# Times-V heads on four column strips, and three dummy matmuls per batch left out, in a decoder layer

### What is the reference?

```python
q = _layernorm(q, qn_w, qn_b)          # per head
k = _layernorm(k, kn_w, kn_b)
q = _apply_rope(q) * scale
attn = jnp.einsum('bhqd,bhkd->bhqk', q, k)
attn = jax.nn.softmax(attn, axis=-1)
o = jnp.einsum('bhqk,bhkd->bhqd', attn, v)
o = o.transpose(0, 2, 1, 3).reshape(b, s1, c)
return o @ out_w.T + out_b
```

### Which lines change?

```diff
@@ max_T(b)
                 if b >= 1:
                     pe.wait_ge(s_negm, b)
-                if b >= AHEAD:
-                    keep_clock(3)
                 nc.tensor.transpose(ps[0:H, 7, 0:P], M[:, b % RING, :], K["ident"]).then_inc(s_mT, 1)
@@ times_v(u)
                 for j in range(4):
                     c = (b * H + 2 * (4 * half + j) + par) * (HD + 1)
-                    last = mm(ps[TILE * (u % 4):TILE * (u % 4 + 1), 5 + b % 2, j * P:(j + 1) * P], VA[:, c:c + TILE],
+                    last = mm(ps[TILE * j:TILE * (j + 1), 5 + b % 2, (u % 4) * P:(u % 4 + 1) * P], VA[:, c:c + TILE],
                               EXPS[:, u % 4, j * P:(j + 1) * P], start=True, stop=True)
                 last.then_inc(s_pv, 1)
@@ attention_rows(b)
-                tt(blk(KP, b).rearrange("p (h d) -> p h d", d=HD), o[:, :, 0:HD],
-                   RD[:, b, :][:, :, None].to_broadcast([P, H, HD]), ALU.mult).then_inc(s_on, 1)
+                tt(blk(KP, b).rearrange("p (j r d) -> p r j d", j=4, r=4), o[:, :, 0:HD].rearrange("p (r j) d -> p r j d", r=4),
+                   RD[:, b, :].rearrange("p (r j) -> p r j", r=4)[:, :, :, None].to_broadcast([P, 4, 4, HD]), ALU.mult).then_inc(s_on, 1)
```

### Where does the old version spend its time?

How to read it: one execution, slowest core, us unless ns; L and a number is a source line. 1 busy time by engine, 2 the same in 40 slices (tenths; PEclk the granted TensorE clock), 3 DMA queues, 4 the chain that set the end, 5 groups by cost and what they waited for, 6 DMA issues and landing times.

```text
span 384.3 us, 7465 instructions
## 1 busy us (share of the span) xinstructions
PE 309.6 (81%) x2521; PEld 251.1 (65%) x2521; DVE 186.3 (48%) x660; ACT 155.6 (40%) x365; POOL 95.2 (25%) x126
## 2 busy tenths in 40 slices
PE   1899774997995679999999999992108899999990
PEld 0688663544764347677777777772107799999990
DVE  5542558403144564544666575446600266566560
ACT  2232153376684065455444444441102634434330
POOL 2000037023051231300340400302500234434432
PEclk9999997599899689999999999999556999999996
DMA  8600027018977734160153000000269000000000
GB/s 228 208 2 1 2 82 157 7 39 210 172 247 147 201 90 78 43 124 3 29 145 51 30 2 3 31 1 17 80 134 271 2 14 20 14 16 18 3 17 13
DMA packets 30530, 28.36 MB, mean 74 GB/s; under 512 B 2829, under 2 KB 27024, under 8 KB 30498
## 3 DMA queue, kind: packets, MB, share of 16 engines
q1 hardware_dynamic: 28884, 25.24, 27.9%
q0 software_dynamic: 1328, 2.66, 2.1%
q10 hardware_dynamic: 288, 0.07, 0.1%
HBM read 17.85 MB, written 10.37 MB: 73 GB/s over the span
## 4 chain that ended last, share of the span: by engine, by line
PE 71%; DVE 7%; DMA 6%; ACT 6%; issue 5%; POOL 3%; SPq 0%; POOLq 0%; DVEq 0%; ACTq 0%
PE ps L671 15%; PE ps L789 9%; PE ps L798 9%; PE ps L393 5%; PE ps L649 5%; PE ps L385 3%; PE ps L556 3%; PE ps L687 2%; PE ps L416 2%; DMA QPK<-q_packed_scratch 2%; PE ps L457 2%; DVE N L1032 2%; POOL sorted_scratch L1394 1%; PE ps L471 1%; PE ps L777 1%
## 5 line engine op out<-in xcount | busy, mean ns | idle before, releaser
L671 PE MATMUL ps<-CTX,VA 128*32 128x128 f32 x512 | 67.3, 276 | 0.0
L1137 DVE TENSOR_REDUCE M<-ps 128x4 f32<-128x512 f32 x64 | 43.6, 690 | 44.6 <-PE ps L614 44.0
L671 PEld LDWEIGHTS ps<-CTX,VA 128*32 128x32 f32 x512 | 50.4, 110 | 6.6 <-issue 0.2
L964 ACT ACTIVATE CTX<-ps 128x512 f32<-128x512 f32 x64 | 38.0, 598 | 38.9 <-PE ps L649 38.2
L1005 ACT ACTIVATE KPK<-ps,EB 128x128 f32<-128x128 f32 x80 | 24.6, 359 | 41.7 <-PE ps L789 41.7
L789 PE MATMUL ps<-QPK,EW 128*128 x320 | 39.1, 276 | 0.8 <-ACT QPK L990 0.8
L798 PE MATMUL ps<-EW,KPK 128*128 128x128 f32 x320 | 39.7, 277 | 0.0
L1313 DVE TENSOR_SCALAR KPK<-ps,EB 128x128 f32<-128x128 f32 x80 | 22.5, 345 | 34.8 <-PE ps L789 34.8
L798 PEld LDWEIGHTS ps<-EW,KPK 128*128 128x128 f32 x320 | 38.0, 192 | 0.0
L789 PEld LDWEIGHTS ps<-QPK,EW 128*128 128x128 f32 x320 | 37.3, 192 | 1.0 <-issue 1.0
L393 PE MATMUL ps<-C 128*128 128x128 f32 x116 | 20.5, 326 | 17.2 <-issue 17.2
(11 more groups left out here) (185 smaller groups left out, 516.3 us busy)
## 6 DMA issues: line engine op xcount, KB each, us to landing
k_packed_scratch<-PART SPq DMA_DIRECT2D x24, 128.0 KB, 2.4
KPK<-k_packed_scratch SPq DMA_DIRECT2D x8, 384.0 KB, 6.6
q_packed_scratch<-PART SPq DMA_DIRECT2D x24, 128.0 KB, 2.4
QPK<-q_packed_scratch SPq DMA_DIRECT2D x8, 384.0 KB, 5.9
KPK<-sorted_scratch SPq DMA_DIRECT2D x13, 198.0 KB, 4.2
EW<-in_eW_dram SPq DMA_DIRECT2D x1, 2048.0 KB, 13.9
sorted_scratch<-XW SPq DMA_DIRECT2D x8, 198.0 KB, 4.7
X<-in_x_dram SPq DMA_DIRECT2D x4, 256.0 KB, 4.3
```

The costliest lines, as they stand in the source:

```text
L671: last = mm(ps[TILE * (u % 4):TILE * (u % 4 + 1), 5 + b % 2, j * P:(j + 1) * P], VA[:, c:c + TILE], EXPS[:, u % 4, j * P:(j + 1) * P], sta ...
L964: A(EXPS[:, u % 4, :], ps[:, 2 + u % 2, :], ACT.Exp).then_inc(s_exp, 1)
L1137: nc.vector.tensor_reduce(M[:, b % RING, c:c + 4], bank_rows(u % 2), AX.X, ALU.max).then_inc(s_max, 1)
```

### How long did it take before?

| | us |
|---|---|
| median of 3 runs | 384.93 |
| lowest and highest run | 384.18, 387.55 |
| the profiled execution | 386.47 |
| its span, first to last instruction | 384.3 |
| PE busy | 309.6 |
| DVE busy | 186.3 |
| ACT busy | 155.6 |
| POOL busy | 95.2 |
| mean granted clock of PE | 0.919 |

### Faster or slower?

The edit saved 4.0% of the run time.

The changed kernel takes 370.8 us (median of 4 runs, 370.1 to 376.0) where the kernel before takes 386.1 (median of 4): a ratio of 0.960, 95% interval 0.954 to 0.967. It is faster by 15 us, and not by the 31 us that I forecast; 370.8 lies outside the range of 344 to 366. Medians here are over all runs; the ratios leave out the few slow runs, those over 1.5% above the fastest of their kernel. The profiled execution took 370.08 us, its span is 368.0.

What follows compares the result with a forecast made beforehand. PE was taken to bound the attention loop. PE alone would save 49 us; with ACT, DVE and DMA waits the loop goes from 118.1 to 87.4 us, a 30.7 us gain: 354.0 us, range 344 to 366.

Steps and rivals of the forecast that it cites:

- the dummies: Attention loop: removing the dummy matmuls from 14 of 16 batches saves 0.77 us each, 10.8 us of PE.
- The strips' own speed: Times-V over four strips: 0.40 us to the next shape in place of 0.99, 38 us of PE over 64 units.
- program-order rival: Times-V passes keep program order between strips: a unit saves 0.33 us, not 0.59; 361 us; chance 0.15.
- serial case: Times-V: four strips don't run together, so only the gain from removing dummy matmuls remains; 374 us; chance 0.06.
- draining one: Times-V: every change of strip inside a unit drains the array, 23 us more, less 10.8; 397 us; chance 0.03.
- What is late next: Attention loop: ACT waits make plain batches 4.1 us instead of PE's 3.71; DVE sets 5.4 to 5.5 in late batches.
- my list: Attention loop: forecast time of each of the 16 batches, from 2.9 us (batch 0) to 6.5 us (batch 6).
- my 83.4 without collisions: Attention loop: sum of the forecast batch times, 83.4 us, before adding 4 us for late DMAs.
- copy wait: Attention loop: PE's result transposes wait about 0.2 us per batch for ACT's copy of the results.
- 4 us for collisions: Attention loop: the negated maxima's small DMA is delayed while packed queries are read, costing 4 us in all.
- my 87.4: Attention loop: forecast length after the change, 83.4 plus 4 us, against 118.1 before.
- clock rival: Attention loop: PE's clock falls to half, adding 0.5 to 1.5 us for some ten batches, 10 us; 364 us; chance 0.13.

Runs made afterwards that it cites:

- e13: The change with two strips per unit, result copy one unit earlier, expert-bias operations behind the sort, POOL's first eight indirect DMAs held until behind the loop: 366.8 us (one run).
- e9_change_again: The changed kernel profiled and timed once more, nothing altered: 370.0 us, 0.948 of the kernel before.
- e4: The change with POOL's three expert-bias operations moved behind the issue of the sort: 367.8 us, 0.946 of the kernel before.
- e2: The kernel before the change without its dummy matmuls, heads still on one strip per unit: 377.3 us, 0.974 of the kernel before.
- e1: The change with the three dummy matmuls per batch put back ahead of the transposed maxima: 377.4 us, 0.976 of the kernel before.

### Why was the prediction wrong?

*What bounds the kernel before, and the dummies*: right. 10.8 us forecast, 10.1 measured (7.7 if the change's other loop is taken).

*The strips' own speed*: right, and a little better: 0.35 us from Times-V to the next shape, not 0.40. The program-order rival fell at once, and with it the serial and the draining one: eight passes in 0.43 us leave no room for them. (Three sums of the prediction were off: that rival's plain batch, 6.84 - 0.77 - 4 x 0.33, is 4.75 and not 4.95 us; its loop of 93 gives 360, not 361; and 355.8 less 1.5 is 354.3, not 354.0. They decide nothing.) The `KP` write took 0.29 us as before.

*What is late next*: right in size as long as the clock is full. Where profiles had it at 1.00, many batches are those of my list: 3 to 5 14.7 us (15.1), 9 5.5 (5.3), 12 5.6 (5.5), 13 5.3 (5.3). Others are not: 7 and 11 took 4.9 and 4.4 (5.5 each), 14 7.2 (5.1). e13's loop, two strips with the copy and bias moves, is 85.3 beside my 83.4 without collisions. Single terms were off and partly made up for each other: the copy wait was about 0.7 us per batch and not 0.2; the 4 us for collisions of the DMA of the maxima hardly came (PE waited for it 0.7 us); not seen at all were up to 2.4 us of POOL beside DVE in batch 8, although the kernel before has one such slow step, and 4.6 us beside the indirect DMAs. Together they came to little: if each batch of the changed kernel's loop is taken from the profile, of the change, e9_change_again or e4, that had it at or nearest 1.00, the sum is 88.5 us, an estimate (batches 8 and 10 had some low clock even there). That is 1.1 above my 87.4, and the other 9.2 of the 10.3 us are the clock. That the single terms cancel so well is luck.

*The step that failed* is the one by which the clock rival got 0.13 and not the first place: "After the change PE is busy about 3.7 of 5.4 us in the DVE-bound batches, 0.69, near the stretch that kept the clock". It compared busy shares in which every pass counts with 0.27 us, and in which passes that run at the same time count as PE at work. In the changed kernel PE was recorded busy 2.06, 1.70 and 2.31 of the 3.40 us ahead of the three falls in the loop:

```profile
153.90:157.30 3.40, 2.06 (x36) 1.10 (x36) 2.58 (x4) 2.25 (x5) 0.80 (x1) 1.00 0.01 1
191.40:194.80 3.40, 1.70 (x28) 0.91 (x28) 3.30 (x5) 1.67 (x3) 3.29 (x3) 1.00 0.60 115
232.40:235.80 3.40, 2.31 (x36) 1.44 (x38) 2.29 (x11) 2.75 (x6) 0.00 (x0) 1.00 0.00 0
```

Yet in the same loop the clock stayed at 1.00 after a stretch with less on PE than the last of these:

```profile
217.70:221.10 3.40, 2.10 (x36) 1.24 (x36) 3.13 (x12) 2.27 (x4) 0.00 (x0) 1.00 0.01 1
```

So the busy share of the records doesn't tell such stretches apart. The sentence behind it, "the array has less to do than that share says", was the argument to follow: the same passes on one, two and four strips gave 0, 0 to 13 and 34 to 56 us of low clock. Whether it is the overlap itself that counts, or that PE then stands idle more often, these runs do not separate. The rival's size was also too low: "0.5 to 1.5 us for some ten batches" was 1.4 to 2.5 for about six. Its 5.5 to 6 us at half clock hold for a plain batch (5.9 in batches 11 and 12 of e4), but leave out what other batches have on PE beside their units: there PE is busy all through (7.76 of 7.77 us in batch 13). The clock rival, at 364 us, had the mechanism; with the 11 us estimated above and the 2.7 that the part behind the loop took longer, my 354 becomes about 368. The serial case's 374 us is nearer to 370.8 only by number, since its mechanism did not occur.

### What carries over to other kernels?

Work that becomes denser on TensorE can pay with the clock: where another engine then sets the pace, price every stage at 1.2 GHz too, and do not take PE's recorded busy share as a reason against it. A slower arrangement of the same passes (two strips and not four) can be the faster kernel, and dummies cost PE's time: in none of the five kernels that had them in the loop did they pay. To tell a clock's cost from its being a side effect, compare the same batch of the same kernel at both levels.

### What did the runs show of the hardware?

- Four column strips with the same 128 rows and different moving data run fully side by side: eight f32 passes in 0.43 us against 1.06 for eight on one strip, and 0.63 on two.
- Small DVE steps beside POOL's large element-wise operations took 1.67, 0.37 and 0.90 us and not 0.16, each ending within 0.03 us of the POOL operation beside it.
- The loop of the kernel before without its dummies kept 1.00 (e2); three f32 dummies per batch did not keep it once the strips overlapped (e1, 37 us of low clock).
- With two strips, the batches beside which POOL issued four indirect DMAs were 2.8 and 1.4 us longer than without them (one run); in the changed kernel's batch 14 ACT and DVE both stood still until 232.3 us, with their inputs there since 230. In the kernel before, where PE was always busy, the same DMAs cost the batches nothing.
